# Value layout with the key head innermost, and sixteen value stores behind the load of the next x

## The diff under test

`v_dram` gets the order (feature, group, token block, head, token), so that values come into the partitions with the key head innermost. The rows of `osb` then need no reordering: the quotient is written contiguously, where its output was written with a stride of 8 elements, and the masks come from one `ownrow`. The store of the values is cut from 2 transfers a chunk, with runs of 1 KB, to 16, with runs of 128 B from 16 partitions each, and moves from behind the key store to behind the load of the next x (for chunk 0: behind `load_keys`). The load keeps two transfers with runs of 128 B.

```diff
-        ownrow = sb("ownrow", [128, 2, CB])
+        ownrow = sb("ownrow", [128, 1, CB])
...
-        v_dram = nc.dram_tensor("v_dram", [2, HD, NH, CB // 2, S], F32, kind="Internal").ap()
+        v_dram = nc.dram_tensor("v_dram", [HD, 2, CB, NH, SH], F32, kind="Internal").ap()
...
+            def store_values(p):
+
+                after(sp, a_kxb, p, 2)
                 after(sp, d_vt, p - 1, 32)
                 for f in range(2):
-                    sp.dma_start(v_dram[:, 8 * f:8 * f + 8].rearrange("g d h b s -> (d h) g (b s)"),
-                                 (kx_1 if p == 1 else kx)[:, f, :].rearrange("p (g n) -> p g n", g=2)).then_inc(d_vw, 16)
+                    for i in range(8):
+                        sp.dma_start(v_dram[8 * f + i].rearrange("g q h s -> h (g q) s"),
+                                     (kx_1 if p == 1 else kx)[16 * i:16 * i + 16, f, :].rearrange("p (n s) -> p n s", s=SH)
+                                     ).then_inc(d_vw, 16)
...
-                after(sp, d_vw, p, 32)
+                after(sp, d_vw, p, 256)
                 after(sp, a_vc, p - 1, 2)
                 for g in range(2):
-                    sp.dma_start(vt[:, :, SH * g:SH * g + SH], v_dram[g].rearrange("d h b (z s) -> (h b z) d s", z=2)
+                    sp.dma_start(vt[:, :, SH * g:SH * g + SH], v_dram[:, g].rearrange("d q h s -> (q h) d s")
                                  ).then_inc(d_vt, 16)
...
             load_keys(0)
+            store_values(0)
             load_values(0)
...
                     sp.dma_start(xin[:, :, :], t["x"][:, (a + 1) * NT:(a + 2) * NT, :]).then_inc(d_x, 16)
+                if p is not None:
+                    store_values(p)
...
-                ve_.reduce_sum(ownrow[:, 0, :], ident[:, :].rearrange("p (b x) -> p b x", b=CB), AX.X)
-                ordered(ve_.reduce_sum(ownrow[:, 1, :], ident[:, :].rearrange("p (x b) -> p b x", b=CB), AX.X))
+                ordered(ve_.reduce_sum(ownrow[:, 0, :], ident[:, :].rearrange("p (b x) -> p b x", b=CB), AX.X))
...
-                tt(osb[:, h, :].rearrange("p (i j b) -> p i b j", i=4, b=CB),
-                   es[:, h, :].rearrange("p (i b j) -> p i b j", i=4, b=CB),
-                   rz[:, h, :].rearrange("p (i b) -> p i b", b=CB).unsqueeze(3).to_broadcast([128, 4, CB, NH]), ALU.mult
-                   ).then_inc(s_p, 1)
+                tt(osb[:, h, :].rearrange("p (q j) -> p q j", j=NH), w, rz[:, h, :].unsqueeze(2).to_broadcast([128, 32, NH]),
+                   ALU.mult).then_inc(s_p, 1)
...
-                    after(ve_, d_vw, c - 1, 32)
+                    after(ve_, d_vw, c - 1, 256)
```

More of the change, by code:

```diff
@@ L497, in _ @@
             sp.wait_ge(d_kw, 32 * NC)
-            sp.wait_ge(d_vw, 32 * NC)
+            sp.wait_ge(d_vw, 256 * NC)
             sp.wait_ge(d_ow, 16 * NC)
@@ L1529, in own_rows @@
             def own_rows():
-                ve_.reduce_sum(ownrow[:, 0, :], ident[:, :].rearrange("p (b x) -> p b x", b=CB), AX.X)
-                ordered(ve_.reduce_sum(ownrow[:, 1, :], ident[:, :].rearrange("p (x b) -> p b x", b=CB), AX.X))
+                ordered(ve_.reduce_sum(ownrow[:, 0, :], ident[:, :].rearrange("p (b x) -> p b x", b=CB), AX.X))
                 ve_.reduce_sum(own4[:, 0, :], ownrow[:, 0, :].rearrange("p (g b) -> p b g", g=2), AX.X)
-                ve_.reduce_sum(own4[:, 1, :], ownrow[:, 1, :].rearrange("p (b z) -> p b z", z=2), AX.X)
+                ve_.reduce_sum(own4[:, 1, :], ownrow[:, 0, :].rearrange("p (b z) -> p b z", z=2), AX.X)
                 ve_.reduce_sum(own2[:, 0, :], ownrow[:, 0, :].rearrange("p (g b) -> p g b", g=2), AX.X)
-                ve_.reduce_sum(own2[:, 1, :], ownrow[:, 1, :].rearrange("p (b z) -> p z b", z=2), AX.X)
+                ve_.reduce_sum(own2[:, 1, :], ownrow[:, 0, :].rearrange("p (b z) -> p z b", z=2), AX.X)
                 ve_.wait_ge(s_const, 8)
```

## What the kernel has to compute

```python
kx = modulated_linear(x, s, k_aff_w, k_aff_b, k_w, k_b)
kx = kx.reshape(B, N, H, D)                  # H = 16 heads, D = 16
q = k = v = kx
scores = jnp.einsum('bnhd,bnjd->bnhj', q, k) / math.sqrt(D)
A = jax.nn.softmax(scores, axis=-1)
out = jnp.einsum('bnhj,bnjd->bnhd', A, v).reshape(B, N, F)
out = modulated_linear(out, s, o_aff_w, o_aff_b, o_w, o_b)
```

## Baseline

| what | number |
| --- | --- |
| time, median of 3 runs | 464.28 us (463.31 to 465.48) |
| profiled execution: its own time, its span | 464.3 us, 462.5 us |
| PE, DVE, ACT, POOL busy | 85%, 73%, 50%, 39% of the span |
| chain that ended last | PE 54%, DVE 26%, issue 9%, ACT 6%, POOL 3% |
| DMA packets, those under 512 B | 93127, 71443 |
| SyncE's queue waiting for the turned values (ACT `kc`, L1265), ahead of `load_values` | 72.3 us in 5 waits |
| `v_dram` store, `vt` load: size, median time to landing | 256 KB, 3.2 us; 256 KB, 4.5 us |

### One profiled run, no edit

One profiled execution on the slowest core, in us unless ns is written; L12 is line 12 of the kernel. 1 busy time (PEld: TensorE's weight loads), 2 busy tenths in 40 slices (PEclk: granted clock), 3 DMA queues, 4 the chain that ended last, 5 costly groups with the idle time before them and its releaser, 6 DMA issues.

```text
span 462.5 us, 10671 instructions
## 1 busy us (share of the span) xinstructions
PE 393.4 (85%) x4444; PEld 235.3 (51%) x4444; DVE 339.4 (73%) x634; ACT 232.1 (50%) x340; POOL 178.3 (39%) x143
## 2 busy tenths in 40 slices
PE   5999787778789879987998799879887888899984
PEld 4698456445445545454545454545454445634532
DVE  1447759877996689778977887588748768986774
ACT  1011145883864668456854586467647657503010
POOL 3002999663134134413441334133513452344231
PEclk9999975869999999999999999999999999989996
DMA  6738999987668185827773656252536041423011
GB/s 226 300 106 212 260 261 304 255 229 239 134 184 240 68 221 149 233 88 192 179 211 109 175 151 174 102 137 96 145 130 161 28 136 47 120 69 91 1 46 45
DMA packets 93127, 72.34 MB, mean 156 GB/s; under 512 B 71443, under 2 KB 78679, under 8 KB 92695
## 3 DMA queue, kind: packets, MB, share of 16 engines
q1 hardware_dynamic: 88503, 54.07, 42.6%
q0 software_dynamic: 3424, 11.54, 7.6%
q10 hardware_dynamic: 1152, 6.05, 4.0%
HBM read 50.37 MB, written 21.27 MB: 155 GB/s over the span
## 4 chain that ended last, share of the span: by engine, by line
PE 54%; DVE 26%; issue 9%; ACT 6%; POOL 3%; DMA 1%; SPq 0%; DVEq 0%; POOLq 0%; ACTq 0%
PE ph L837 16%; PE pp L794 5%; PE ph L846 5%; PE ph L794 4%; PE pp L855 3%; PE pk L732 2%; DVE h L1751 2%; PE pk L837 1%; PE pp L865 1%; DVE xn L1855 1%; DVE hid L1785 1%; DVE stats L1801 1%; PE pp L1063 1%; DVE stats L1759 1%; PE pp L846 1%
## 5 line engine op out<-in xcount | busy, mean ns | idle before, releaser
L523 POOL TENSOR_TENSOR demod<-demod,neghalf 128x32 f32<-128x32 f32 x8 | 44.9, 5670 | 39.0 <-DVE demod L1584 39.0
L1271 ACT ACTIVATE bd<-kc,own 128x512 f32<-128x512 f32 x62 | 40.3, 717 | 0.0
L1260 ACT ACTIVATE bd<-kc,own 128x512 f32<-128x512 f32 x50 | 32.0, 720 | 0.0
L802 PE MATMUL pk<-ident,osb 128*128 128x128 f32 x128 | 21.2, 290 | 8.7 <-DVE osb L1663 4.9
L837 PE MATMUL ph<-tT,w 128*128 128x512 f32 x56 | 27.5, 636 | 1.0 <-DVE tT L1756 0.7
L846 PE MATMUL ph<-w,hid 128*128 128x256 f32 x112 | 27.9, 392 | 0.0
L837 PE MATMUL ph<-x2T,w 128*128 128x512 f32 x56 | 25.8, 604 | 0.0
L837 PE MATMUL ph<-hnT,w 128*128 128x512 f32 x56 | 25.7, 601 | 0.0
L560 POOL TENSOR_TENSOR attnT<-attnT,style 128x1024 f32<-128x1024 f32 x6 | 11.6, 1938 | 36.3 <-DMA attnT<-av_dram 36.3
L837 PE MATMUL ph<-xnT,w 128*128 128x512 f32 x56 | 25.2, 592 | 0.0
L794 PE MATMUL pp<-xT,kwT 128*128 128x512 f32 x48 | 22.2, 605 | 2.8 <-DVE xT L1702 2.8
(11 more groups left out here) (342 smaller groups left out, 946.9 us busy)
## 6 DMA issues: line engine op xcount, KB each, us to landing
up_gb<-up_dram SPq DMA_DIRECT2D x10, 512.0 KB, 8.6
xin<-in_x SPq DMA_DIRECT2D x8, 512.0 KB, 5.2
kt<-k_dram SPq DMA_DIRECT2D x8, 512.0 KB, 5.0
vt<-v_dram SPq DMA_DIRECT2D x16, 256.0 KB, 4.5
x1r<-x_dram SPq DMA_DIRECT2D x8, 512.0 KB, 7.5
av_dram<-av SPq DMA_DIRECT2D x8, 512.0 KB, 4.1
attnT<-av_dram SPq DMA_DIRECT2D x8, 512.0 KB, 4.0
down_gb<-down_dram SPq DMA_DIRECT2D x7, 512.0 KB, 6.0
```

The costliest lines, as they stand in the source:

```text
L523: gp.tensor_tensor(q, q, neghalf[:, 0:4 * CB].rearrange("p (l a b) -> p l a b", l=2, a=2), ALU.pow).then_inc(gs_dem, 1)
L802: ins = tr(pk[:, o:o + 128], osb[:, h, 128 * i:128 * i + 128], ident[:, :])
L1260: fn(kb[:, h, :, 16 * b:16 * b + 16], kc[:, h, :, :], ACT.Copy, scale=own4[:, 0, b:b + 1]).then_inc(s, 1)
L1271: fn(vb[:, h, :, 16 * b:16 * b + 16], vc[:, h, :, :], ACT.Copy, scale=own4[:, 1, b:b + 1]).then_inc(s, 1)
```

## Measured

New time over old: 1.0351, so slower.

The changed kernel takes 480.67 us (median of 4 runs, 480.02 to 489.06), the kernel before, beside it on the same chip, 464.88 us. The ratio is 1.0351 (95% interval 1.0304 to 1.0398): 3.5% slower. Executions at a lower granted clock (the one of 489.06 us here) are left out of the ratios, so a ratio need not be the quotient of the two medians. The profiled execution took 480.0 us with a span of 478.2 us, 15.7 us more than the span before.

What follows compares the result with a forecast made beforehand. In the steady steps TensorE was taken to set the pace (54% of the chain of waits), with VectorE joining in the norms. The sum was 464.3 - 1.6 + 1, about 463.6 us, between 460 and 468.5.

Steps and rivals of the forecast that it cites:

- The quotient falls to the time of its contiguous neighbour: VectorE's 16 quotients: from 1091 ns to the 691 ns of the subtraction just before, 6.4 us of VectorE time in all.
- Four quotients lie on the path: Two quotients in the fill and two in the last chunk's attention step shorten the chain by 0.40 us each, 1.6 us.
- In steady steps the queue hides the sixteen issues: SyncE's queue, 14 us ahead of the values' load, hides 14 added issues a chunk, about 0.5 us each, 7 us.
- In the fill I count 1 us lost: Second chunk's keys stored later than 69.1 us, but their load freed from 4.1 us of value stores: 1 us lost.
- The strongest way to the other side: In the fill, small transfers back up at 2 us an issue, queue some 5 us late: 469 us; slower by over 0.5%: 0.27.

## Afterwards

### Why the prediction failed

The prediction was 463.6 us (its sum comes to 463.7) with a range to 468.5; the kernel took 480.67 us against 464.88, a ratio of 1.0351. The main cause is the value stores of the first two chunks, sixteen transfers each behind the wait for the key store, which make SyncE's queue late while the pipeline fills: with those two chunks stored as before (two wide transfers right behind the key store, without the new order, so that their output differs), and the other six as changed, the kernel took 462.7 us, ratio 0.9945 (0.9904 to 0.9987). Within that interval the rest of the change costs nothing: the quotient alone gave 0.9927 (0.9892 to 0.9962).

*The quotient falls to the time of its contiguous neighbour, 0.40 us less each.* Right: 1091 to 691 ns. The Trainium skill, VectorE: DVE Perf Modes, section "The TRN2 errata", gives (N+151)/0.96 ns for a float32 `tensor_tensor` add, 691 ns at 512 elements, and the trace agrees. For the slow form, the Trainium skill, SBUF — State Buffer, section "Door 1: The DMA port swizzle", says that each access that crosses to a new 16-byte line pays a penalty; the old output, with its stride of 32 bytes, took 400 ns more than the contiguous one, which fits, though no run held the stride apart from the access pattern's fourth dimension, which went with it.

*Four quotients lie on the path, 1.6 us, and in the steady steps the gain only lengthens idle time.* Partly right. With the quotient alone the kernel came to 0.9927 of before (0.9892 to 0.9962), which is 3.4 us, at least 1.8. In the profiled executions the fill from the second chunk's `kx` to the fourth's gave 0.6 us and the last chunk's two quotients 0.7, near the 0.8 forecast for each. But the steady steps were not free of them: from the fourth `kx` to the eighth 190.1 us became 189.5, and the step behind gave 0.3 more. The other 1.9 us between the two spans (462.5 and 458.3 us) have no quotient in them: 1.3 lie ahead of the first, and 0.6 behind the last, a stretch that took 68.9 to 70.4 us in other executions with the contiguous quotient.

*In steady steps the queue hides the sixteen issues.* Right. They took 9 to 10 us of a stretch in which the queue had waited 14 to 15, and the step from the fifth to the sixth chunk took 47.4 us, as with the quotient changed alone (47.7 before), while the DMA share rose from 0.61 to 0.69.

*In the fill I count 1 us lost.* This step failed: the fourth chunk's `kx` came 18.9 us late. The small number rested on a gain of 4.1 us, as the second chunk's key load would no longer stand behind the value stores. That gain is not there. The key load waits for the key store to land, and goes out 10.1 us after that store's issue before and 10.5 us after the change; the queue only waits longer at that place, 6.4 us instead of 1.3. The size of a burst was about right (7.8 to 8.9 us for sixteen issues, where 7 us was forecast for the fourteen added). What was missed is how the bursts add up with what stands around them in the queue:

- The number. The first chunk's stores make the second chunk's key store 10.8 us late (79.9 against 69.1 us); with two wide stores at the new place it is 4.8 us late, so the number makes up 6. The second chunk's burst holds back the third chunk's key store and, behind it, the first attention output, loaded at 119.9 instead of 104.4 us (109.9 with two wide stores). The queue came to that key store 19.4 us later (at 107.3 against 88.0 us); the 7.6 us for which it had waited for `kx` there took up a part, and 11.8 were left.
- The place. The queue waits ahead of a key load until the key store has landed. Before, the value store was issued ahead of that wait, and the second chunk's value load followed its key load by 2.2 us; with two wide stores issued behind the wait it followed by 7.1 us, as the landings come one after the other. With two wide stores in every chunk at the new place the kernel took 1.0142 of before (1.0101 to 1.0182), where the quotient alone took 0.9927: the place alone costs 2.1%, about 10 us. Sixteen stores in place of two add another 2.1% there (1.0351).
- A coupling. VectorE does not write `kx` of the third chunk until the value stores of the second have landed, though they lie in another buffer. It waited 17.3 us and TensorE stood still for 18.6 us. With that wait narrowed to the chunk's own buffer, the kernel still took 1.0267 of before (1.0229 to 1.0304): 0.8% came back, with intervals that just touch, and the first attention output was still loaded at 120.8 us. So the queue was the path and this wait mostly a shadow of it.

*The strongest way to the other side: at 2 us an issue the queue runs 5 us late for keys and attention outputs, 469 us.* The right way, but too small: the queue was 11 us late for the second chunk's keys and 15 us for the first attention output. The 5 us do not follow from the 2 us either, which for fourteen more issues would be 28. It did not need them: 0.5 to 0.6 us each was enough. The Trainium skill, Perfetto Trace Analysis, section "What 'DMA-bound' means", names an issuing engine whose track is solid with DMA slices as a limit of its own. The trace agrees for this stretch of the fill: from 90.4 to 111 us SyncE issued transfers with one gap of 1.5 us.

What the prediction did not weigh either is that place and number act on each other. Sixteen stores put back at the old place took 479.74 to 490.11 us in four runs, about as much as at the new one (480.02 to 489.06); there the third chunk's burst stood ahead of the store of the first attention output (121.5 us, 111.1 in the changed kernel). Two at the new place took 471.2 us, where two at the old place, with the quotient changed alone, took 461.4.

What stays open is how the lost 16 us split exactly between the second and the third chunk's transfers, and how much the lower clock added: the first output projection took 6.25 us instead of 3.67, behind TensorE's idle time, and no run held the clock apart from the wait.

### What to carry to other kernels

For a queue that issues in order, write down the fill as its own timeline: what is issued, what is waited for, and which landing stands ahead of which. Here a store issued before a wait landed within that wait's time (the two loads 2.2 us apart), and the same store behind it added a landing of its own (7.1 us apart); the slack of the steady step says nothing of either. When a layout makes more, smaller transfers, price the chunks that fill the pipeline by themselves. Storing them in the old form removed the loss here, but that run left out the new order, so a kernel that does so must still read these chunks in the old order; that was not tried.

### What the runs showed of the hardware

In the changed kernel, transfers of 32 KB with runs of 128 bytes took SyncE 0.45 us each to issue (median; 0.30 to 2.34). A burst of sixteen took 7.8 to 9.9 us, and 11.2 us in the third chunk. With all sixteen right behind the key store it took 12.0, 12.5 and 13.0 us in the first three chunks and 8.7 to 9.5 in the others, and with the first two chunks as before 13.7 us in the third. In the steady steps, 0.62 of the DMA engines' time instead of 0.52 (first two chunks as before, against the quotient alone; a 94.0 us window in both) did not lengthen the step at all.
